# Edge-attribute scores in a graph and expert network: from GpSimd and VectorE in the first graph layer to VectorE in the first expert layer, with one buffer in place of several

### Which function is being tuned?

```python
def _L0_gnn_ref(...):                        # graph layer 0
    f1 = feature1 @ w_f1a @ w_f1b * gate_edge
    h1 = segment_sum(x[src] * f1, dst, num_segments=N)
    h1 = h1 @ c1_wl + c1_bl + x @ c1_wr
    h1 = leaky(h1 @ lin1_w + lin1_b)
    ...                                      # h2 in the same way, with f1 * gate_edge
    h = jnp.concatenate([h1, h2], axis=1) @ cat_w + cat_b
    ...                                      # normalised over all nodes

def _L0_ffn_ref(x, Wr, br, W1, b1, W2, b2, gamma, beta):   # expert layer 0
    logits = jnp.mean(x, axis=1) @ Wr + br   # so all nodes have the same two of eight experts
    ...
    h = jax.nn.gelu(jnp.einsum('nd,edf->enf', xf, W1) + b1[:, None, :])
    y = jnp.einsum('enf,efd->end', h, W2) + b2[:, None, :]
    ...

def _L1_gnn_ref(x, edge_index, edge_attr, Wn, bn, We, be, attn):   # graph layer 1
    h = x @ Wn.T + bn
    e = edge_attr @ We.T + be                # edge_attr is 10000 x 128
    a = leaky_relu(jnp.sum((h[src] + e) * attn, axis=-1), 0.01)
    m = segment_max(a, dst, num_segments=N)
    a = jnp.exp(a - m[dst])
    ...
```

### Which lines change?

The multiplication on GpSimd and the four sums on VectorE leave graph layer 0. Expert layer 0 makes the scores instead, with one `tensor_tensor_reduce` of VectorE for each of the 80 columns (125 partitions x 128), each one waiting for the one before: 40 before the experts' second weights are scaled, 40 behind. One buffer of 80 x 128 elements per partition now holds, in turn, the gathered rows and gates of graph layer 0, the attributes, and then two of the broadcasts and the one-hots of graph layer 1. The attributes are still loaded in `l0m`, two parts ahead of the store of `end_rows` in place of one. The first broadcast is issued at the end of `l0m`'s loads and goes into the mask's own tile; the second waits for both experts and 40 scores, the third for all 80 scores. Cut to its core:

```diff
+        self.vrow = sb("vrow", [TP, P])
...
-            gate = [sb(f"gate{h}", [TP, 4, C]) for h in range(GATES)]
-            feat = [sb(f"feat{h}", [118, 2, TP]) for h in range(GATES)]
+            spaces = [rows.flat[:, k * 4 * C:(k + 1) * 4 * C] for k in range(3 + GATES + 1)]
+            gate = [v.rearrange("p (u c) -> p u c", u=4) for v in spaces[3:3 + GATES]]
             later = [m.count[:, :, :].rearrange("p t n -> p (t n)"), m.mask_s[:, :].bitcast(F32)]
-            xg = [sb(f"xg{h}", [TP, 4, C])[:, :, :] for h in range(3)]
+            feat = [sb(f"feat{h}", [118, 2, TP])[:, :, :] for h in range(2)]
+            feat += [later[1][0:118, 16 * C + k * 2 * TP:16 * C + (k + 1) * 2 * TP].rearrange("p (v n) -> p v n", v=2)
+                     for k in range(3)]
+            xg = [v.rearrange("p (u c) -> p u c", u=4) for v in spaces[0:3]]
...
-            fg = [sb(f"fg{v}", [TP, 2, C]) for v in range(2)]
+            fg = [spaces[3 + GATES].rearrange("p (v u c) -> p v u c", v=2, u=2)[:, v, :, :] for v in range(2)]
...
-            ea = sb("ea", [TP, ET, P])
             block = inner.enter_context(nc.Block())
-            EQ = ET // 4
...
-                ea_d = A["edge_attr_128"].rearrange("(e p) c -> p e c", p=TP)
-                start_bands(sp, ea[:, 0:EQ, :], ea_d[:, 0:EQ, :], s("ea0"))
+                for j in range(2):
+                    rows.load_attr(A, sp, j)
                 sp.wait_ge(s("ends16"), 1)
                 sp.dma_start(m.end_rows.rearrange("n t p -> t n p"), ends16[:, :, :]).then_inc(s("end_rows"), 16)
-                for j in range(1, 4):
-                    start_bands(sp, ea[:, j * EQ:(j + 1) * EQ, :], ea_d[:, j * EQ:(j + 1) * EQ, :], s(f"ea{j}"))
+                for j in range(2, 4):
+                    rows.load_attr(A, sp, j)
                 sp.wait_ge(s("end_rows"), 16)
+                rows.load_source(m, sp)
...
-                def weigh(j):
-                    pool.wait_ge(s(f"ea{j}"), 32)
-                    nc.gpsimd.tensor_tensor(ea[:, j * EQ:(j + 1) * EQ, :], ea[:, j * EQ:(j + 1) * EQ, :],
-                                            vrow[:, :].unsqueeze(1).to_broadcast([TP, EQ, P]), ALU.mult).then_inc(s("weighed"), 1)
-
-                for j in range(4):
-                    weigh(j)
...
-                def scores(j):
-                    dve.wait_ge(s("weighed"), j + 1)
-                    steps(nc.vector.tensor_reduce(m.score_e[:, j * EQ:(j + 1) * EQ], ea[:, j * EQ:(j + 1) * EQ, :], AX.X, ALU.add))
...
-                scores(0)
...
-                scores(1)
...
-                scores(2)
...
-                scores(3)
...
-        srow = sb("srow", [TP, E], F16)
+        junk = sb("junk", [TP, P])
...
-            rows.load(m, sp, srow[:, :])
+            for j in range(2):
+                sp.wait_ge(s(f"expert{j}"), 16)
+            sp.wait_ge(s("scored"), ET // 2)
+            rows.load_places(m, sp)
+            sp.wait_ge(s("scored"), ET)
+            rows.load_drow(m, sp)
...
+            def edge_scores(j):
+                dve.wait_ge(rows.sem(f"attr{j}"), 32)
+                for e in range(j * (ET // 4), (j + 1) * (ET // 4)):
+                    if e:
+                        dve.wait_ge(s("scored"), e)
+                    nc.vector.tensor_tensor_reduce(junk[:, :], rows.attr[:, e, :], m.vrow[:, :], 1.0, 0.0, ALU.mult, ALU.add,
+                                                   m.score_e[:, e:e + 1]).then_inc(s("scored"), 1)
+
+            for j in range(2):
+                edge_scores(j)
             for j in range(2):
                 dve.wait_ge(s(f"expert{j}"), 16)
                 steps(nc.vector.tensor_scalar(expert[j][:, 1024:2048], expert[j][:, 1024:2048], c[:, 13 + j:14 + j],
                                               None, ALU.mult), s("w2_scaled"))
+            for j in range(2, 4):
+                edge_scores(j)
             dve.wait_ge(rows.sem("srow"), 32)
-            steps(nc.vector.tensor_scalar(m.mask_s[:, :], srow[:, :], m.pcol[0:TP, :], None, ALU.is_equal))
+            steps(nc.vector.tensor_scalar(m.mask_s[:, :], m.mask_s[:, :].bitcast(F16), m.pcol[0:TP, :], None, ALU.is_equal))
...
-        self.drow = st.sb("drow", [TP, E], F16)
-        self.oh = st.sb("oh", [TP, 2, 4, N])
-        self.flat = self.oh[:, :, :, :].rearrange("p h u n -> p (h u n)")
-        self.places = self.flat.bitcast(F16)
-
-    def load(self, m, eng, srow):
-        row = lambda n: m.end_rows[n].rearrange("t p -> (t p)")[None, :].to_broadcast([TP, E])
-        start_bands(eng, srow, row(0), self.sem("srow"))
-        start_bands(eng, self.places, row(1), self.sem("places"))
-        start_bands(eng, self.drow[:, :], row(2), self.sem("drow"))
+        self.flat = st.sb("flat", [TP, ET * P])[:, :]
+        self.attr = self.flat.rearrange("p (e c) -> p e c", c=P)
+        half = 4 * 2 * N
+        self.oh = self.flat[:, 0:half].rearrange("p (h u n) -> p h u n", h=2, u=4)
+        self.places = self.flat[:, 0:half].bitcast(F16)
+        self.drow = self.flat[:, half:2 * half].bitcast(F16)
+
+    def row(self, m, n):
+        return m.end_rows[n].rearrange("t p -> (t p)")[None, :].to_broadcast([TP, E])
+
+    def load_attr(self, A, eng, j):
+        part = slice(j * (ET // 4), (j + 1) * (ET // 4))
+        start_bands(eng, self.attr[:, part, :], A["edge_attr_128"].rearrange("(e p) c -> p e c", p=TP)[:, part, :],
+                    self.sem(f"attr{j}"))
+
+    def load_source(self, m, eng):
+        start_bands(eng, m.mask_s[:, :].bitcast(F16), self.row(m, 0), self.sem("srow"))
+
+    def load_places(self, m, eng):
+        start_bands(eng, self.places, self.row(m, 1), self.sem("places"))
+
+    def load_drow(self, m, eng):
+        start_bands(eng, self.drow, self.row(m, 2), self.sem("drow"))
 
 
 def build(nc, A, out):
     with ExitStack() as ctx:
         m = Memory(nc, ctx)
-        l0_gnn(nc, m, A)
-        with ExitStack() as between:
-            rows = EdgeRows(nc, between)
+        with ExitStack() as early:
+            rows = EdgeRows(nc, early)
+            l0_gnn(nc, m, A, rows)
             l0_ffn(nc, m, A, rows)
             l1_gnn(nc, m, A, rows)
         for layer in (l1_ffn, l2_gnn, l2_ffn, l3_gnn, l3_ffn):
```

More of the change, by code:

```diff
@@ L245, in spans, with l0_gnn @@
         return back
-def l0_gnn(nc, m, A):
+def l0_gnn(nc, m, A, rows):
     names = ["c1_wl", "c1_wr", "c2_wl", "c2_wr", "lin1_w", "lin2_w"]
@@ L261, in l0_gnn @@
         wf = st.sb("wf", [118, C])
-        vrow = st.sb("vrow", [TP, P])
         c0 = st.sb("c0", [TP, 2])
@@ L347, in _ @@
                 act.wait_ge(s("attn_done"), 1)
-                nc.scalar.activation(vrow[:, :], m.ps[0:TP, 0, 0:P], ACT.Copy).then_inc(s("vrow"), 1)
+                nc.scalar.activation(m.vrow[:, :], m.ps[0:TP, 0, 0:P], ACT.Copy).then_inc(s("vrow"), 1)
                 nc.scalar.activation(c0[:, 0:1], m.ps[0:TP, 0, P:P + 1], ACT.Copy).then_inc(s("vrow"), 1)
```

### What did one profiled run look like?

How to read it: one execution, slowest core, us unless ns; L and a number is a source line. 1 busy time by engine, 2 the same in 40 slices (tenths; PEclk the granted TensorE clock), 3 DMA queues, 4 the chain that set the end, 5 groups by cost and what they waited for, 6 DMA issues and landing times. The chain is left out here.

```text
span 1006.6 us, 11825 instructions
## 1 busy us (share of the span) xinstructions
PE 737.2 (73%) x3162; PEld 515.5 (51%) x3163; DVE 423.1 (42%) x1020; ACT 198.1 (20%) x425; POOL 299.2 (30%) x259
## 2 busy tenths in 40 slices
PE   4879989895218659479769999594458850859976
PEld 2544434473215559467557777453357740635354
DVE  6747857677622456533241111523411124542510
ACT  3730000221103000047303333100112210110120
POOL 3888870044000067888230000101311115010000
PEclk8979999897558955569769999796579995875958
DMA  5889982182494023333111210004647741020001
GB/s 129 167 235 192 192 170 62 34 136 38 94 186 102 10 70 88 84 84 81 35 64 53 62 55 18 28 1 160 228 155 277 276 135 52 21 66 1 1 0 26
DMA packets 73180, 97.30 MB, mean 97 GB/s; under 512 B 24941, under 2 KB 58037, under 8 KB 72173
## 3 DMA queue, kind: packets, MB, share of 16 engines
q1 hardware_dynamic: 44665, 61.42, 24.4%
q0 software_dynamic: 24144, 27.58, 11.3%
q10 hardware_dynamic: 4314, 7.63, 2.4%
HBM read 83.84 MB, written 12.57 MB: 96 GB/s over the span
## 5 line engine op out<-in xcount | busy, mean ns | idle before, releaser
L1016 POOL DMA_INDIRECT l1g_G<-l_nodes,srci x80 | 102.3, 1279 | 30.4 <-issue 24.1
L539 PE MATMUL ps<-l0e_msg,l0e_oh 125*125 125x512 f32 x192 | 90.9, 621 | 2.0 <-DVE l0e_msg L470 1.9
L1170 PE MATMUL ps<-l1g_wg,er_oh 125*125 125x257 f32 x192 | 51.4, 417 | 10.5 <-ACT l1g_wg L1035 8.0
L539 PEld LDWEIGHTS ps<-l0e_msg,l0e_oh 125*125 125x125 f32 x192 | 35.6, 194 | 41.3 <-issue 40.9
L1290 DVE SCALAR_TENSOR_TENSOR l1f_acc<-ps,l1f_gate,l1f_acc 125x256 f32<-125x256 f32 x40 | 19.4, 484 | 85.4 <-PE ps L1264 85.4
L1279 ACT ACTIVATE l1f_h<-ps,l1f_coefs 128x313 f32<-128x313 f32 (+1 forms) x64 | 39.2, 612 | 57.7 <-PE ps L1268 57.7
L1170 PEld LDWEIGHTS ps<-l1g_wg,er_oh 125*125 125x125 f32 x192 | 37.1, 202 | 17.5 <-issue 11.7
L191 PE MATMUL ps<-ident,xn 125*128 125x125 f32 x70 | 14.5, 381 | 40.9 <-DVE xn L175 40.9
L340 POOL DMA_INDIRECT mask_s<-l_nodes,srci x32 | 41.5, 1298 | 9.8 <-issue 9.8
L669 POOL TENSOR_TENSOR l0m_ea<-l0m_ea,l0g_vrow 125x2560 f32<-125x2560 f32 x4 | 22.8, 5700 | 68.6 <-DMA l0m_ea<-in_edge_attr 68.6
L1158 PE MATMUL ps<-l1g_at,ident 80*125 80x125 f32 x160 | 34.7, 419 | 5.2 <-DVE l1g_tick L1104 4.7
(11 more groups left out here) (478 smaller groups left out, 1481.3 us busy)
## 6 DMA issues: line engine op xcount, KB each, us to landing
l2f_w<-in_l2f_w SPq DMA_DIRECT2D x34, 512.0 KB, 4.5
l0e_gate<-in_edge_attr SPq DMA_DIRECT2D x20, 480.0 KB
l1f_w<-in_l1f_w SPq DMA_DIRECT2D x24, 256.0 KB, 2.6
l0m_ea<-in_edge_attr SPq DMA_DIRECT2D x4, 1200.0 KB
l_sorted<-l2f_empty SPq DMA_DIRECT2D x1, 3584.0 KB
l_results<-l2f_empty SPq DMA_DIRECT2D x1, 3328.0 KB
l2f_xb<-l_sorted ACTq DMA_DIRECT2D x19, 128.0 KB, 4.7
l0f_srow<-end_rows SPq DMA_DIRECT2D x1, 2343.8 KB
```

What stands on the lines that cost most here:

```text
L539: nc.tensor.matmul(m.ps[0:TP, bass.ds(tile, 1), :].rearrange("p b c -> p (b c)"), oh[b][:, u, k * TP:(k + 1) * TP], msg[b][:, u, :, :].rea ...
L1016: pool.indirect_dma_start(out=G[:, e, :], out_offset=None, in_=table, in_offset=bass.IndirectOffsetOnAxis(ap=m.srci[:, e:e + 1], axis=0),) ...
L1170: nc.tensor.matmul(m.ps[0:TP, bass.ds(tile, 1), 0:C + 1].rearrange("p b c -> p (b c)"), oh[:, h, u, k * TP:(k + 1) * TP], wg[h][:, u, :], ...
```

### How fast was the old version?

| what | value |
|---|---|
| median of three executions | 1006.43 us |
| the profiled execution | 1008.22 us |
| its span in the profile | 1006.6 us, mean granted TensorE clock 0.795 |
| busy share of the span | PE 73%, DVE 42%, POOL 30%, ACT 20% |
| 200 to 240 us (dense layers of `l0m`) | PE 29.41 us busy, DVE 34.59 us, POOL 22.80 us |
| 280 to 300 us (experts on their way) | PE 5.00 us, DVE 3.46 us, DMA share 0.95, 191 GB/s |
| first result of the experts taken up (line 882) | at 336.71 us |
| dense layers of the experts, line 909 | 10.93 us from 305.79, then 8.68 us from 317.56 |
| second expert product, line 918 | 17.43 us from 326.08 |

### What was predicted before the run?

Two stretches were each taken as bound by a wait: VectorE stalled by GpSimd, and experts behind broadcasts. 13.5 + 16 = about 30 us less gave 976 us; predicted 977 us, 8 in 10 between 965 and 990.

### What happened to the run time?

Change in run time: -2.5%.

| | before | after |
|---|---|---|
| median of 4 executions beside each other | 1005.63 us | 980.80 us |
| lowest to highest | 998.66 to 1016.17 us | 978.59 to 984.43 us |
| ratio (95% interval) | | 0.9754 (0.9709 to 0.9799): faster |
| profiled execution, its span | 1008.22, 1006.6 us | 984.43, 982.8 us |
| mean granted TensorE clock | 0.795 | 0.795 |

Timed again in a later session, the changed kernel took 982.56 us beside 1012.46 us for the kernel before: 0.971 (0.9642 to 0.9778). Ratios are estimated over the fast executions alone, so they can differ by a few tenths of a per cent from the quotient of the medians beside them. The medians put the gain at 24.8 us (four executions of each kernel) and at 29.9 us (four against nineteen); the two intervals allow 20 to 36 us.

What follows compares the result with a forecast made beforehand.

Steps and rivals of the forecast that it cites:

- GpSimd holds VectorE: Dense block of graph layer 0: without GpSimd's multiplications, the last layer starts 11 us earlier and its products take 2 us less; 13.5 us.
- The broadcasts hold up the experts: Expert layer 0: experts share the DMA engines with 7.3 MB of broadcasts issued ahead; moving these removes 16 us.
- The reductions hide: Expert layer 0: 80 added VectorE reductions, 0.34 us each, 27 us, leave VectorE free at 317.5, before TensorE's first result at 320.
- The way to no gain: Expert layer 0: chained reductions cost 0.8 us each, VectorE is free only near 354, kernel 1010 us; chance of within 2%: 0.17.

### Why was the prediction right, and what it did not price?

**The outcome.** The prediction was 977 us, between 965 and 990, and faster. Measured were 980.80 us against 1005.63 (0.9754), and 982.56 against 1012.46 in a later session. The main cause is that TensorE has lost two long waits: the dense block of graph layer 0 went from 68.87 to 54.93 us and expert layer 0 from 85.74 to 68.65 us, 31.0 us together in the traces. The forecast took its 30 us from 1006.43 us, the median of three executions; from the medians of nineteen later ones, 1011.05 and 1012.46, the same 30 us would have given 981 and 982 us.

**GpSimd holds VectorE (said: 13.5 us; measured: 13.9).** The prediction said that GpSimd's multiplications stall VectorE's leaky operations, so that TensorE waits. After the change the last dense layer started 11.7 us earlier in the block (said: 11) and its 32 products took 2.1 us less (said: 2); behind them the block lost 0.1 us (said: 0.5). With the multiplications alone left out of the kernel before, the pair of leaky operations took 1.53 instead of 6.7 us, and the block 13.0 us less. With VectorE's sums left out instead, a pair still took 6.57 us when a multiplication had started 0.4 us ahead of it. Holding only the fourth multiplication until the pair was done, with the same work, made the block 5.0 to 5.4 us shorter. The Trainium skill, "SBUF — State Buffer", section "Who interferes with whom", states that a VectorE instruction with two SBUF inputs contends with a GpSimd instruction that reads SBUF, and that "Issue order, not op shape, decides who blocks". The traces agree: in the kernel before, an operation on 1x50 elements began at 206.49, beside a multiplication from 206.19 to 211.79, and ended at 211.85; it takes 0.19 us alone. A multiplication that started 0.21 us behind a leaky operation was the one that was held, and took 6.02 us instead of 5.60. A copy out of PSUM in the midst of another multiplication took its usual 0.68 us.

**The broadcasts hold up the experts (said: 16 us; measured: 17.1).** The prediction said that three broadcasts issued ahead of the experts keep the DMA engines busy while TensorE waits, and it put the first expert's landing at 8 us after its gather when nothing stands in front. With the broadcasts alone moved, and the scores left where they were, it was taken up after 6.4 us, the expert layer took 17.7 us less and the kernel 990.71 against 1011.05 us (0.9788). With two of the three broadcasts put back into the changed kernel, TensorE waited 11.14 us for the experts and the layer grew by 10.7 us. In the changed kernel the experts are there when TensorE is done with the bias products, so from there on TensorE itself limits the layer. The wait of 16.05 us is gone, and the 1 us beyond the forecast comes from the products: the 64 of both experts follow in one stretch of 19.48 us, where before they took 20.45 us, with a gap of 0.84 us ahead of the second expert.

**The reductions hide (said: 0.34 us each, VectorE free 52.9 us after the layer's start; measured: 0.33 us and 52.2 us).** These are the 80 reductions on VectorE that make the scores in the expert layer. The first result of TensorE came 55.0 us after that start (said: 55.4). VectorE then waited 2.87 us for it. The way to no gain, reductions at 0.8 us each, did not come. The two delayed broadcasts were issued at 283.09 and 297.70 us and first needed at 327.95, where nothing waited for them; the one moved ahead was there for the mask at 297.60.

**What was not priced: the unchanged layers.** The traces of the two stretches give 31.0 us, the timed executions 24.8 and 29.9. From graph layer 1 on, nothing was changed, yet that part took 656.3, 660.0 and 663.9 us in three traces of the kernel before, and 664.2 and 662.4 us in two of the changed one. Graph layer 2 alone takes 52.7 or 60.7 us, and the difference is the granted clock: in the midst of the layer it fell to 0.50 in all six traces with the longer length, for 15 us in the one read closely, with TensorE busy; in the four traces with the shorter length it stayed at 1.00 there. The kernel before shows both lengths in three traces. The changed kernel shows the longer one in both of its two; with two broadcasts put back it showed the shorter. The first block of graph layer 0 varies as well, from 191.8 to 196.9 us in six traces of kernels that leave it as it was; it took 195.0 and 195.4 us in the changed kernel. The prediction covered all this only by its width. The first pair of traces met the shorter length before and the longer after, which is why they differ by 23.8 us and not by 31.

**What stays open.** The kernel without GpSimd's multiplications had a block 13.0 us shorter, and yet the whole time fell only by 0.4% by its ratio, 0.9961 (0.9915 to 1.0007), so by 8.6 us at most. Its one trace had 665.2 us from graph layer 1 on, 1.3 to 8.9 us more than the three of the kernel before. Whether that was the clock's chance in its ten executions, or an effect of when the later layers start, wasn't separated; nor was it whether the change makes the longer graph layer 2 more likely. So the share of each half in the timed gain is less certain than the traces make it look. The half of the broadcasts is shown in the whole time (0.9788), but that kernel's dense block was also 4.2 us shorter, because the fourth multiplication came behind the pair. The half of GpSimd is shown firmly only in its block. In the whole time, the kernel with the fourth multiplication held back (0.9935) and the one without VectorE's sums (0.9928) can't be told apart from the unchanged kernel timed against itself (0.9976, 0.9942 to 1.0010). The best sign of it there, across sessions and with intervals that overlap, is that the changed kernel, whose dense block is 9 to 10 us shorter than that of the kernel with the broadcasts alone moved, took 980.80 and 982.56 us, 8 to 10 us less than that kernel's 990.71.

### What carries over to other kernels?

Where GpSimd works beside VectorE, look at short VectorE operations with two SBUF inputs in the timeline: if one of them lasts until just behind the end of a GpSimd operation, it is held and not busy, and either the order (5 us of the dense block here, for one held multiplication) or the engine has to change. A load that is needed late should not be issued in front of one that a computed index releases: with 7.3 MB of broadcasts issued ahead of it, 3.6 MB of which still moved beside it, a gather of 6.4 us took 24.7. Read a change's worth from the stretch that it touches, and use whole times only against the spread of the unchanged rest, 656 to 664 us for the same instructions here.

### What was not expected of the hardware?

- The granted clock of TensorE can fall to 0.50 in the midst of a stretch in which it is busy for 14.20 of 15.00 us, and graph layer 2 has only the two lengths, 52.6 to 52.7 and 60.6 to 60.9 us, in ten traces.
- Whether a hold of 5 us happens was decided by when a DMA landed: the fourth multiplication started 0.24, 0.89 and 0.55 us ahead of the pair in the three traces of the kernel before, and 1.5 us behind the pair's start in the kernel with the broadcasts moved.
- A gather beside broadcasts of another queue got 1.20 of 4.80 MB, about a quarter, and not a half.
